# A two-stage sequence kernel on one core: LN2 to x1n rebuilt, xn turned by VectorE and DMAs, other work and banks moved

## The chip, the core and the metric

The kernel runs on one core of a Trainium2 chip. A core has five engines that each work through a queue of their own in order: TensorE (PE in the profile; its weight loads are PEld), VectorE (DVE), ScalarE (ACT), GpSimd (POOL) and SyncE (SP), which here only issues DMA transfers. They meet in semaphores alone. SBUF is the working memory of 128 partitions; TensorE writes into eight PSUM banks of 128 x 512 fp32, and VectorE and ScalarE read those. The metric is the device time in microseconds of one execution; less is better.

## What is computed

The input x has 2 sequences of 4096 tokens with 512 channels. Two stages follow each other, each between two layer norms (LN1 to LN4) and with a residual:

```python
def _layernorm(x, axis=-1, eps=1e-05):
    m = jnp.mean(x, axis=axis, keepdims=True)
    v = jnp.var(x, axis=axis, keepdims=True)
    return (x - m) / jnp.sqrt(v + eps)
...
        delta = jax.nn.softplus(jnp.einsum('btc,ch->bth', x, Wdelta) + bdelta)
        A_log = -jax.nn.softplus(A)
        A_bar_log = delta * A_log
        B_bar = delta * (jnp.einsum('btc,ch->bth', x, Wb) + bb)
        A_log_cum = jnp.clip(jnp.cumsum(A_bar_log, axis=1), -20.0, 20.0)
        A_log_cum_shifted = jnp.concatenate([jnp.zeros_like(A_log_cum[:, :1, :]), A_log_cum[:, :-1, :]], axis=1)
        B_shift = B_bar * jnp.exp(-A_log_cum_shifted)
        h = jnp.exp(A_log_cum) * jnp.cumsum(B_shift, axis=1)
        out = jnp.einsum('bth,hc->btc', h, Wc) + bc + jnp.einsum('btc,cd->btd', x, Wd) + bd
...
            xr = mu_r * x + (1.0 - mu_r) * x_prev
            xk = mu_k * x + (1.0 - mu_k) * x_prev
            r = jax.nn.sigmoid(jnp.einsum('btc,dc->btd', xr, W_r))
            k = jnp.einsum('btc,dc->btd', xk, W_k)
            k_act = jnp.square(jax.nn.relu(k))
            out = r * jnp.einsum('btc,dc->btd', k_act, W_v)
...
    x = x + _layernorm(_L0_attn_ref(_layernorm(x, axis=-1), ...
    x = x + _layernorm(_L0_ffn_ref(_layernorm(x, axis=-1), ...
```

## The kernel before

The tokens are cut into 16 tiles of 512, taken from the two sequences in turn; a tile has four blocks (`tb`) of 128 tokens. A product works on fp32 operands split into a high part (rounded, `_hi`) and the rest (`_lo`), and takes three matmuls: hi x hi, hi x lo, lo x hi (`three`, lines 221 to 227). Every engine runs `first()`, then `step(t)` for t = 1 to 15, and `last()`; steps 2 to 13 are a loop. The order within a step is written out by hand for each engine. In a step the first stage works on tile t and the second on tile u = t - 1.

TensorE's `step`: `proj` (z and b, 24 matmuls), `k_product` (four times 12), then for each block `att_x` and `att_h` (15 matmuls) and `t1`, which turns a block of the next tile's normed input xn by four transposes against `ident` (line 272). Then three `r_product`s, `t2` (line 284), which turns x1n of two blocks, the fourth `r_product`, two more `t2`, and four `v_product`s. The products of K and R share two banks, `kr0` and `kr1`: `r_product(u, 2)` waits until `sigmoid(u, 0)` on ScalarE has read `kr0`.

Around it: VectorE takes the statistics of LN1 (`ln1_stats`), makes the decay (`log_decay`), the scan (`recurrence`), squares relu(k) and takes its low half (`k_lo`), mixes a token with the one before it (`mix`, with ScalarE's `scale_prev`; once for K, once for R), takes the low halves (`mix_rest`, `xT_lo_block`), adds the bias to the att sum and takes LN2's statistics (`ln2_stats`), takes LN3's (`ln3_stats`), writes x1n (`x1n_block`), and gates V by the sigmoid with LN4's statistics (`gate`). ScalarE normalises (`xn_block`, `u2_block`, `u4_block`), rounds high halves (`xT_hi_block`, `mix_round`), and does relu and square (`k_square`), exp and log, and the sigmoids; the sigmoid and the exp need different tables, and each change is an `ACT_TABLE_LOAD`. GpSimd turns variances into factors (`scales`: add epsilon, power of -0.5, times mean, sign) in pairs of blocks, and adds the residuals (`x1_add`, `y_add`). LN2's path is: sum and statistics on VectorE, scales on GpSimd, `u2_block` on ScalarE, `x1_add` on GpSimd, LN3's statistics on VectorE, power on GpSimd, `x1n_block` on VectorE, `t2`. The z and b banks also serve att blocks 2 and 3 and their V products; hence `V_ORDER`, 2, 3, 0, 1.

## Time and profile before

| | |
|---|---|
| three runs, us | 959.98, 957.26, 960.74; median 959.98 |
| profiled execution, span, us | 957.2 |
| TensorE busy, us (share) | 918.3 (96%), 4160 matmuls |
| VectorE | 772.8 (81%), 1387 instructions |
| ScalarE | 549.1 (57%), 881 |
| GpSimd | 338.1 (35%), 532 |
| DMA | 39.35 MB, mean 41 GB/s |
| chain that ended last | PE 89%, DVE 6%, POOL 2%, ACT 1% |

Busy time counts an engine as working while an instruction is in it, so an engine at 96% can still be waiting for the inputs of a small part of its work; which engine sets the pace of one tile is seen in its timeline and in the list of waits. In the timelines a row's first number is its start in us from the span's start, the second its duration, "x2" two instructions in a row, and a bracket the idle time ahead of it with the engine that ended it. Matmuls overlap at their ends: their pace is the distance between starts.

### The profile page before, as it was taken

How to read it: one execution, taken by the hardware profiler on the slowest of the kernel's cores; microseconds unless marked ns; L12 is line 12 of the kernel's file. 1: busy time of each engine (PE TensorE's matmuls, PEld its weight loads, DVE VectorE, ACT ScalarE, POOL GpSimd, SP SyncE). 2: the span in 40 equal slices, each digit the busy share in tenths (PEclk: the TensorE clock that was granted, in tenths of full speed). 3: DMA queues.
4: the chain of work that ended last, by engine and by line, in shares of the span. 5: the costliest groups of instructions: out<-in, count | busy, mean ns of one | idle time of the engine just before them, and what ended most of it. 6: DMA issues, size and time to landing. Idle time of an engine off the chain costs nothing.

```text
span 957.2 us, 12735 instructions
## 1 busy us (share of the span) xinstructions
PE 918.3 (96%) x4160; PEld 744.4 (78%) x4160; DVE 772.8 (81%) x1387; ACT 549.1 (57%) x881; POOL 338.1 (35%) x532
## 2 busy tenths in 40 slices
PE   5669999999999999999999999999999999999995
PEld 4547788888888888888888888888888888888884
DVE  6879797896969879696997969789696978969673
ACT  4446574655656556575655657465565646555533
POOL 2541344423244442334433233442323444232404
...
DMA packets 18455, 39.35 MB, mean 41 GB/s; under 512 B 896, under 2 KB 896, under 8 KB 17920
## 3 DMA queue, kind: packets, MB, share of 16 engines
...
q8 instruction: 12, 0.20, 0.1%
...
## 4 chain that ended last, share of the span: by engine, by line
PE 89%; DVE 6%; POOL 2%; DVEq 1%; ACT 1%; issue 1%; DMA 0%; SPq 0%; POOLq 0%; ACTq 0%
PE kr L225 12%; PE kr L224 12%; PE kr L226 12%; PE av L224 6%; PE av L225 6%; PE av L226 6%; PE zb L224 5%; PE zb L226 5%; PE zb L225 5%; PE bb L225 5%; PE bb L226 5%; PE bb L224 4%; PE tr L284 3%; PE tr L272 3%; DVEq L595 1%; DVE x1n L681 1%
## 5 line engine op out<-in xcount | busy, mean ns | idle before, releaser
L842 POOL TENSOR_TENSOR smalls<-smalls 128x2 f32<-128x2 f32 (+2 forms) x116 | 39.5, 341 | 524.1 <-DVE smalls L596 524.1
L594 DVE BATCH_NORM_STATS2 smalls<-x 128x6 f32<-128x512 f32 x192 | 130.9, 682 | 25.3 <-POOL x L866 20.2
L657 DVE SCALAR_TENSOR_TENSOR mixf<-x1T,vecs,mixf 128x512 f32<-128x512 f32 x128 | 91.6, 746 | 48.6 <-ACT mixf L457 48.6
L464 ACT CAST mix_hi<-mixf 128x512 fp32r<-128x512 f32 x124 | 71.8, 616 | 69.4 <-DVE mixf L657 69.3
L224 PE MATMUL kr<-mix_hi,wk_hi 128*128 128x512 f32 x256 | 101.7, 397 | 3.6 <-issue 3.6
L225 PE MATMUL kr<-mix_lo,wk_hi 128*128 128x512 f32 x256 | 102.7, 401 | 0.0
L226 PE MATMUL kr<-mix_hi,wk_lo 128*128 128x512 f32 x256 | 101.1, 395 | 0.0
L224 PE MATMUL kr<-wr_hi,mix_hi 128*128 128x512 f32 x240 | 98.2, 409 | 0.0
L226 PE MATMUL kr<-wr_hi,mix_lo 128*128 128x512 f32 x240 | 95.5, 398 | 0.0
L225 PE MATMUL kr<-wr_lo,mix_hi 128*128 128x512 f32 x240 | 95.4, 397 | 0.0
L662 DVE TENSOR_TENSOR mix_lo<-mixf,mix_hi 128x512 fp32r<-128x512 f32 x124 | 83.8, 679 | 14.1 <-ACT mix_hi L464 14.0
L844 POOL TENSOR_TENSOR smalls<-smalls 128x2 f32<-128x2 f32 (+2 forms) x116 | 91.1, 785 | 9.1
L866 POOL TENSOR_TENSOR x<-x 128x512 f32<-128x512 f32 x64 | 84.8, 1345 | 23.0 <-ACT x L412 22.9
L877 POOL TENSOR_TENSOR x<-x,sig 128x512 f32<-128x512 f32 x60 | 77.8, 1316 | 32.0 <-ACT sig L412 32.0
L457 ACT ACTIVATE mixf<-x1T,smalls 128x512 f32<-128x512 f32 x128 | 83.5, 712 | 0.7 <-ACT x1T L449 0.2
L427 ACT CAST xT_hi<-tr 128x512 fp32r<-128x512 f32 x62 | 36.0, 586 | 82.3 <-PE tr L272 82.3
L681 DVE TENSOR_SCALAR x1n<-x,smalls 128x512 f32<-128x512 f32 x64 | 47.4, 783 | 35.5 <-POOL smalls L844 35.5
L439 ACT ACTIVATE sig<-kr 128x512 f32<-128x512 f32 x60 | 35.6, 593 | 57.4 <-PE kr L226 57.2
L407 ACT ACTIVATE relu<-kr 128x512 f32<-128x512 f32 x64 | 38.0, 594 | 49.1 <-PE kr L226 35.5
L596 DVE BATCH_NORM_AGGREGATE smalls<-smalls 128x2 f32<-128x6 f32 x256 | 46.6, 182 | 23.7 <-issue 0.5
L412 ACT ACTIVATE x<-x,smalls 128x512 f32<-128x512 f32 x64 | 48.6, 807 | 26.8 <-POOL smalls L850 26.8
L224 PEld LDWEIGHTS kr<-mix_hi,wk_hi 128*128 128x128 f32 x256 | 48.4, 189 | 16.4 <-issue 4.0
...
## 6 DMA issues: line engine op xcount, KB each, us to landing
x<-in_x_dram SPq DMA_DIRECT2D x15, 1024.0 KB, 5.0
out_dram<-x SPq DMA_DIRECT2D x15, 1024.0 KB, 4.3
...
x<-in_w_d_dram SPq DMA_DIRECT2D x1, 1024.0 KB, 6.5
x<-in_w_k_dram SPq DMA_DIRECT2D x1, 1024.0 KB, 11.3
sig<-in_w_r_dram SPq DMA_DIRECT2D x1, 1024.0 KB, 13.2
mixf<-in_w_v_dram SPq DMA_DIRECT2D x1, 1024.0 KB, 15.2
...
```

The costliest lines, as they stand in the source:

```text
L224: pe.matmul(dst, a_hi, b_hi, start=first and n == 0, stop=False)
L225: pe.matmul(dst, a_hi, b_lo, start=False, stop=False)
L226: mm = pe.matmul(dst, a_lo, b_hi, start=False, stop=last and n == len(pairs) - 1)
L457: nc.scalar.mul(mixf[:, c, :], x1T[:, c, 0:TILE], (nmu_r if for_r else nmu_k)[:, c:c + 1]).then_inc(prev_done, 1)
L464: nc.scalar.copy(mix_hi[:, c, :], mixf[:, c, :]).then_inc(mixhi_done, 1)
L594: v.bn_stats(stats[:, kind, tb % 2, :], in_ap).then_inc(bn, 1)
L657: v.scalar_tensor_tensor(mixf[:, c, :], x1T[:, c, 1:], mu, mixf[:, c, :], ALU.mult, ALU.add).then_inc(mixf_done, 1)
L662: v.tensor_tensor(lo[:, c, :], mixf[:, c, :], hi[:, c, :].bitcast(F32), ALU.subtract).then_inc(mix_split, 1)
L681: v.tensor_scalar(x1n[:, tb, :], x1[:, par, tb, :], mv[:, 2, tb, 0:1], rstd[:, 2, tb:tb + 1], ALU.subtract, ALU.mult).then_inc(x1n_done, 1)
L844: g.tensor_tensor(rstd[:, kind, s], vare[:, kind, s], mhalf[:, 0:blocks], ALU.pow).then_inc(rs[kind], 1)
L866: g.tensor_tensor(x1[:, par, tb, :], x1[:, par, tb, :], x[:, par, tb, :], ALU.add).then_inc(x1_done, 1)
L877: g.tensor_tensor(x1[:, par, tb, :], x1[:, par, tb, :], sig[:, tb, :], ALU.add).then_inc(y_done, 1)
```

## The change

- **Turning xn.** For tiles 2 to 15 `t1` goes. VectorE's `turn_xn` transposes each 32x32 square of xn in place (one instruction, 128 x 2048), and SP's `move_xT` moves the squares to their places in the new buffer `xTs` by 16 transfers of 32 partitions x 16 runs of 128 bytes. `xT_hi_block` and `xT_lo_block` read xTs.
- **LN2 to x1n.** x1 is made without LN2's mean: `att_add` on VectorE takes x1 = sum x rstd + x in one instruction and LN3's statistics after it; a constant per token does not matter to LN3. The missing shift (`shift`) goes into LN4's scales. `u2_block` and `x1_add` go. x1n is written by ScalarE (`x1n_block`); its scales are made block by block, with four instructions for each where the power alone was needed, for pairs.
- **Moved to GpSimd:** the four squares of relu(k) (`square`) and R's four low halves (`mix_lo_r`).
- **Banks.** z and b have their own, which `t2` shares; the att sums and V products have four (`av0` to `av3`), the V products go in order 0 to 3, and `t2` of blocks 2 and 3 stands behind `v_product(u, 0)`; all four `r_product`s stand together.
- **Smaller:** the multiplication by A joins the clip after the scan (one instruction less), b-bar takes cum's buffer, the first column of a mix is made apart (`mix_col0`), the low half of V's weights is split by GpSimd, the gates 2 and 3 come last in VectorE's step.

```diff
-        av_bank = [bank("av0"), bank("av1"), z_bank, b_bank]
-        tr_bank = [bank("tr0"), bank("tr1")]
-
-        def att_bank(t, tb):
-
-            return kr_bank[tb - 2] if isinstance(t, int) and t == 0 and tb >= 2 else av_bank[tb]
+        av_bank = [bank(f"av{tb}") for tb in range(TB)]
 
         def t1_bank(t, tb):
 
-            return kr_bank[tb - 2] if isinstance(t, int) and t == 0 and tb >= 2 else tr_bank[tb % 2]
+            return av_bank[tb] if t == 0 and tb >= 2 else kr_bank[tb % 2]
+
+        def t2_bank(t, tb):
+
+            return kr_bank[tb % 2] if isinstance(t, int) and t == 0 else (z_bank, b_bank)[tb % 2]
...
+            def move_xT(t):
+                sp.wait_ge(xn_turned, t - 1)
+                sp.wait_ge(xlo_done, 4 * t)
+                turned = xn[:, :, :].rearrange("p b (c k) -> p (b c) k", c=CH)
+                moved = xTs[:, :, :, :].rearrange("p b c k -> p (b c) k")
+                for g in range(QUADS):
+                    for q in range(QUADS):
+                        sp.dma_start(moved[q * Q:(q + 1) * Q, :, g * Q:(g + 1) * Q],
+                                     turned[g * Q:(g + 1) * Q, :, q * Q:(q + 1) * Q]).then_inc(s_xT, 16)
...
+            def step(t, par, j, more):
+                if after(t, 2):
+                    sp.wait_ge(y_done, 4 * t - 4)
+                    store_y(par, (j - 1) * TB)
+                if more:
+                    move_xT(t + 1)
+                if not (isinstance(t, int) and t >= NT - 2):
+                    sp.wait_ge(x1_done, 4 * t + 4)
+                    load_x(par, (j + 1) * TB)
...
-                    att(t, t1_next=more)
-                r_product(u, 0)
-                r_product(u, 1)
-                r_product(u, 2)
-                t2(t, 0, more)
-                t2(t, 1, more)
-                r_product(u, 3)
-                t2(t, 2, more)
-                t2(t, 3, more)
-                for tb in V_ORDER:
+                    for tb in range(2, TB):
+                        att_x(t, tb)
+                        att_h(t, tb)
+                    pe.wait_ge(s_krv_split, 3)
+                for tb in range(TB):
+                    r_product(u, tb)
+                t2(t, 0)
+                t2(t, 1)
+                v_product(u, 0)
+                t2(t, 2)
+                t2(t, 3)
+                for tb in range(1, TB):
                     v_product(u, tb)
 
...
             def xT_hi_block(t, tb):
-
-                act.wait_ge(t1_ready, 4 * t + tb + 1)
-                nc.scalar.copy(xT_hi[:, :, tb * P:(tb + 1) * P],
-                               t1_bank(t, tb)[:, :].rearrange("p (c k) -> p c k", c=CH)).then_inc(xhi_done, 1)
-
-            def u2_block(t, par, tb):
-                if tb % 2 == 0:
-                    act.wait_ge(nm[1], 2 * t + tb // 2 + 1)
-                normalise(x1[:, par, tb, :], x1[:, par, tb, :], 1, tb).then_inc(u2_done, 1)
+                if after(t, 2):
+                    if tb == 0:
+                        act.wait_ge(s_xT, MOVED * (t - 1))
+                    act.wait_ge(att_ready, 4 * (t - 1) + tb + 1)
+                    source = xTs[:, tb, :, :]
+                else:
+                    act.wait_ge(t1_ready, 4 * t + tb + 1)
+                    source = t1_bank(t, tb)[:, :].rearrange("p (c k) -> p c k", c=CH)
+                nc.scalar.copy(xT_hi[:, :, tb * P:(tb + 1) * P], source).then_inc(xhi_done, 1)
+
+            def x1n_block(t, par, tb):
+                act.wait_ge(nm[2], 4 * t + tb + 1)
+                normalise(x1n_tokens(tb), x1[:, par, tb, :].rearrange("p (c k) -> p c k", c=CH), 2, tb).then_inc(x1n_done, 1)
...
                     softplus_exp_log(t)
-                if not isinstance(t, int) or t >= 2:
-                    u4_block(t - 2, 0)
-                    u4_block(t - 2, 1)
+                    u4_block(t - 2, 2)
+                    u4_block(t - 2, 3)
                 k_square(u, 0)
                 scale_prev(u, 1, 0)
+                if after(t, 2):
+                    decay(t)
                 scale_prev(u, 1, 1)
                 k_square(u, 1)
-                if not isinstance(t, int) or t > 1:
-                    decay(t)
                 scale_prev(u, 1, 2)
                 scale_prev(u, 1, 3)
+                if more:
+                    xn_block(t + 1, 1 - par, 0)
                 k_square(u, 2)
                 if more:
-                    xn_block(t + 1, 0)
-                    xn_block(t + 1, 1)
+                    xn_block(t + 1, 1 - par, 1)
+                    xn_block(t + 1, 1 - par, 2)
                 k_square(u, 3)
-                mix_round(u, 1, 0)
-                mix_round(u, 1, 1)
+                if more:
+                    xn_block(t + 1, 1 - par, 3)
+                for c in range(CH):
+                    mix_round(u, 1, c)
+                x1n_block(t, par, 0)
+                x1n_block(t, par, 1)
                 if more:
                     xT_hi_block(t + 1, 0)
-                mix_round(u, 1, 2)
-                mix_round(u, 1, 3)
-                if more:
-                    xn_block(t + 1, 2)
+                x1n_block(t, par, 2)
+                if more:
                     xT_hi_block(t + 1, 1)
-                    xn_block(t + 1, 3)
+                sigmoid(u, 0)
+                x1n_block(t, par, 3)
+                sigmoid(u, 1)
+                if more:
                     xT_hi_block(t + 1, 2)
-                u2_block(t, par, 0)
-                u2_block(t, par, 1)
-                if more:
                     xT_hi_block(t + 1, 3)
-                sigmoid(u, 0)
-                u2_block(t, par, 2)
-                u2_block(t, par, 3)
-                sigmoid(u, 1)
                 sigmoid(u, 2)
-                x1T_block(t, par, 0)
-                x1T_block(t, par, 1)
                 sigmoid(u, 3)
-                x1T_block(t, par, 2)
-                x1T_block(t, par, 3)
+                for tb in range(TB):
+                    x1T_block(t, tb)
                 for c in range(CH):
                     scale_prev(t, 0, c)
                 for c in range(CH):
                     mix_round(t, 0, c)
-                if more:
-                    u4_block(u, 2)
-                    u4_block(u, 3)
+                u4_block(u, 0)
+                u4_block(u, 1)
...
+            def turn_xn(t):
+                dve.wait_ge(xn_done, 4 * t + 4)
+                xn_all = xn[:, :, :].rearrange("p b d -> p (b d)")
+                v.transpose(xn_all, xn_all).then_inc(xn_turned, 1)
...
+            def att_sum(t, par, j, tb):
+                n = 4 * t + tb
                 if tb == 0:
                     dve.wait_ge(s_stored[par], 16 * j)
-                dve.wait_ge(att_ready, 4 * t + tb + 1)
-                v.tensor_tensor(x1[:, par, tb, :], att_bank(t, tb)[:, :], bias[:, :], ALU.add).then_inc(summed, 1)
-                dve.wait_ge(summed, 4 * t + tb + 1)
-                norm_stats(1, tb, x1[:, par, tb, :], bn2, mv2, 4 * t + tb)
-
-            def ln3_stats(t, par, tb):
-                dve.wait_ge(x1_done, 4 * t + tb + 1)
-                norm_stats(2, tb, x1[:, par, tb, :], bn3, mv3, 4 * t + tb)
-
-            def x1n_block(t, par, tb):
+                dve.wait_ge(att_ready, n + 1)
+                v.tensor_tensor(x1[:, par, tb, :], av_bank[tb][:, :], bias[:, :], ALU.add).then_inc(summed, 1)
+                dve.wait_ge(summed, n + 1)
+                norm_stats(1, tb, x1[:, par, tb, :], n)
+
+            def att_add(t, par, tb):
+                n = 4 * t + tb
+                dve.wait_ge(rs[1], n + 1)
+                v.scalar_tensor_tensor(x1[:, par, tb, :], x1[:, par, tb, :], rstd[:, 1, tb:tb + 1], x[:, par, tb, :],
+                                       ALU.mult, ALU.add).then_inc(x1_done, 1)
+                dve.wait_ge(x1_done, n + 1)
+                norm_stats(2, tb, x1[:, par, tb, :], n)
+                if tb == TB - 1:
+                    v.scalar_tensor_tensor(shift[:, par, :], mv[:, 1, :, 0], -1.0, rstd[:, 1, :], ALU.mult, ALU.mult).then_inc(shift_done, 1)
...
+                att_sum(t, par, j, 0)
+                att_add(t, par, 0)
+                att_sum(t, par, j, 1)
+                att_sum(t, par, j, 2)
+                att_add(t, par, 1)
+                att_sum(t, par, j, 3)
+                att_add(t, par, 2)
+                att_add(t, par, 3)
+                if more:
+                    for tb in range(TB):
+                        xT_lo_block(t + 1, tb)
+                mix_col0(t, par, 0)
+                gate(u, 0)
                 mix(t, 0, 0)
-                for c in range(CH):
-                    if c < CH - 1:
-                        mix(t, 0, c + 1)
-                    mix_rest(t, 0, c)
-                    if more:
-                        gate(u, c)
+                mix(t, 0, 1)
+                mix_lo_k(t, 0)
+                mix(t, 0, 2)
+                mix_lo_k(t, 1)
+                gate(u, 1)
+                mix(t, 0, 3)
+                mix_lo_k(t, 2)
+                mix_lo_k(t, 3)
+                gate(u, 2)
+                gate(u, 3)
...
+            def square(u, f):
+                pool.wait_ge(kahi_done, 4 * u + f + 1)
+                g.tensor_tensor(relu[:, f % 2, :], relu[:, f % 2, :], relu[:, f % 2, :], ALU.mult).then_inc(sq_done, 1)
+
+            def mix_lo_r(u, c):
+                pool.wait_ge(mixhi_done, 8 * u + 4 + c + 1)
+                g.tensor_tensor(mix_lo[:, c, :], mixf[:, c, 0:TILE], mix_hi[:, c, :].bitcast(F32), ALU.subtract).then_inc(mixr_split, 1)
...
-                    scales(0, 0, TB, mv1, 4 * t + 8, t + 3)
-                x1_tile(t, par)
-                y_tile(t - 1, 1 - par)
+                u = t - 1
+                if more:
+                    scales(0, 0, TB, 4 * t + 8, t + 3)
+                for f in range(CH):
+                    square(u, f)
+                mix_lo_r(u, 0)
+                mix_lo_r(u, 1)
+                att_scale(t, 0)
+                mix_lo_r(u, 2)
+                x1n_scales(t, 0)
+                mix_lo_r(u, 3)
+                att_scale(t, 1)
+                att_scale(t, 2)
+                x1n_scales(t, 1)
+                att_scale(t, 3)
+                x1n_scales(t, 2)
+                x1n_scales(t, 3)
+                y_tile(u, 1 - par)
```

On ScalarE, in the middle of the loop's step, before (`x` is x1 here, L412 `u2_block` or `xn_block`, L439 the sigmoid):

```order
L432 ISA
L412 ACTIVATE x<-x,smalls 128x512 [waits ln2_scales]
L412 ACTIVATE x<-x,smalls 128x512
L426 REGISTER_ALU
L427 CAST xT_hi<-tr 128x4x128 [waits t1_ready]
L439 ACT_TABLE_LOAD [waits r_ready]
L439 ACTIVATE sig<-kr 128x512 [waits y_done]
L432 REGISTER_ALU
L412 ACTIVATE x<-x,smalls 128x512 [waits ln2_scales]
L412 ACTIVATE x<-x,smalls 128x512
L439 ACTIVATE sig<-kr 128x512 [waits r_ready] x2
```

ScalarE at the same place in the changed kernel (L409 to x1n is `x1n_block`, L429 `xT_hi_block`, L444 the sigmoid):

```order
L409 ACTIVATE x1n<-x,smalls 128x4x128 [waits ln3_scales]
L432 REGISTER_ALU
L409 ACTIVATE x1n<-x,smalls 128x4x128 [waits ln3_scales]
L423 REGISTER_ALU
L429 CAST xT_hi<-xTs 128x4x128 [waits att_ready,xT_moved]
L432 REGISTER_ALU
L409 ACTIVATE x1n<-x,smalls 128x4x128 [waits ln3_scales]
L429 CAST xT_hi<-xTs 128x4x128 [waits att_ready]
L444 ACT_TABLE_LOAD [waits r_ready]
L444 ACTIVATE sig<-kr 128x512 [waits y_done]
L432 REGISTER_ALU
```

The first sigmoid stood behind two `u2_block`s on LN2's scales; now it stands behind three `x1n_block`s on LN3's.

On GpSimd, in the same part of the step, before (L842 to L850 are LN2's scales, L866 `x1_add`):

```order
L842 TENSOR_TENSOR smalls<-smalls 128x2 [waits mv2]
L843 ISA
L844 TENSOR_TENSOR smalls<-smalls 128x2 [waits ln2_vare]
L848 TENSOR_TENSOR smalls<-smalls 128x2 [waits ln2_rstd]
L850 TENSOR_TENSOR smalls<-smalls 128x2 [waits ln2_mean_rstd]
L865 REGISTER_ALU
L866 TENSOR_TENSOR x<-x 128x512 [waits u2_done] x2
L841 REGISTER_ALU
L842 TENSOR_TENSOR smalls<-smalls 128x2 [waits mv2]
L843 REGISTER_ALU
L844 TENSOR_TENSOR smalls<-smalls 128x2 [waits ln2_vare]
L848 TENSOR_TENSOR smalls<-smalls 128x2 [waits ln2_rstd]
```

GpSimd at that place in the changed kernel (L865 is `mix_lo_r`, L828 and L830 epsilon and power):

```order
L865 TENSOR_TENSOR mix_lo<-mixf,mix_hi 128x512 [waits mix_hi_done]
L827 REGISTER_ALU
L828 TENSOR_TENSOR smalls<-smalls 128x1 [waits ln2_mean_var]
L830 TENSOR_TENSOR smalls<-smalls 128x1 [waits ln2_vare]
L864 REGISTER_ALU
L865 TENSOR_TENSOR mix_lo<-mixf,mix_hi 128x512 [waits mix_hi_done]
L828 TENSOR_TENSOR smalls<-smalls 128x1 [waits ln3_mean_var]
L830 TENSOR_TENSOR smalls<-smalls 128x1 [waits ln3_vare]
L836 TENSOR_TENSOR smalls<-smalls 128x1 [waits ln3_rstd]
L841 TENSOR_TENSOR smalls<-smalls 128x1 [waits ln3_mean_rstd]
L864 REGISTER_ALU
L865 TENSOR_TENSOR mix_lo<-mixf,mix_hi 128x512 [waits mix_hi_done]
```

The scales of LN2 and LN3 now alternate, block by block, with R's low halves, so a power for LN2 can stand behind a wait for LN3's statistics of an earlier block.

## Rows read from the trace of the kernel before

**Rows 1.** Waits of TensorE: engine line <- releaser: us in total, times, longest us

```profile
PE tr L272 <- DVE xT_lo L609: 2.0, 1, 2.0
```

**Rows 2.** Timeline of TensorE in one tile: start us, us, engine, line, operation

```profile
462.15 0.39 PE L224 MATMUL zb<-xT_hi,wdelta_hi 128*128 128x512 f32 x1
...
478.85 0.39 PE L224 MATMUL av<-wd_hi,xT_hi 128*128 128x512 f32 x1
...
482.11 0.40 PE L226 MATMUL av<-wc_hi,h_lo 128*128 128x512 f32 x1
...
483.01 0.40 PE L225 MATMUL av<-wd_lo,xT_hi 128*128 128x512 f32 x1
...
494.48 0.48 PE L224 MATMUL kr<-wr_hi,mix_hi 128*128 128x512 f32 x1
...
518.77 0.39 PE L224 MATMUL zb<-xT_hi,wdelta_hi 128*128 128x512 f32 x1
```

**Rows 3.** Timeline of ScalarE in the same tile, idle time before in brackets

```profile
470.65 0.60 ACT L407 ACTIVATE relu<-kr 128x512 f32<-128x512 f32 x1 [1.53 <-PE kr L226]
...
471.82 1.33 ACT L457 ACTIVATE mixf<-x1T,smalls 128x512 f32<-128x512 f32 x2
...
477.51 1.51 ACT L412 ACTIVATE xn<-x,smalls 128x512 f32<-128x512 f32 x2
...
497.60 1.28 ACT L439 ACT_TABLE_LOAD   x1 [2.26 <-PE kr L226]
498.89 0.60 ACT L439 ACTIVATE sig<-kr 128x512 f32<-128x512 f32 x1
```

**Rows 4.** Timeline of VectorE in the same tile

```profile
470.46 0.85 DVE L621 TENSOR_SCALAR soft<-delta,smalls 128x512 f32<-128x512 f32 x1
...
471.48 1.28 DVE L625 TENSOR_TENSOR_SCAN cum<-soft,cum 128x512 f32<-128x512 f32 x1
...
473.45 0.69 DVE L631 TENSOR_TENSOR soft<-cum 128x512 f32<-128x512 f32 x1
...
485.77 0.68 DVE L668 TENSOR_TENSOR x<-av,bias 128x512 f32<-128x512 f32 x1
...
487.39 0.69 DVE L609 TENSOR_TENSOR xT_lo<-tr,xT_hi 128x512 fp32r<-128x512 f32 x1
```

**Rows 5.** Timeline of GpSimd: two adds in a tile, scales at the end

```profile
493.31 2.54 POOL L866 TENSOR_TENSOR x<-x 128x512 f32<-128x512 f32 x2 [0.93 <-ACT x L412]
...
951.74 0.19 POOL L842 TENSOR_TENSOR smalls<-smalls 128x1 f32<-128x1 f32 x1 [0.47 <-DVE smalls L596]
...
952.97 0.19 POOL L850 TENSOR_TENSOR smalls<-smalls 128x1 f32<-128x1 f32 x1
```

**Rows 6.** Timelines of GpSimd and VectorE: a weight split, and both engines at 865

```profile
22.77 5.55 POOL L858 TENSOR_TENSOR wk_lo<-x,wk_hi 128x2048 fp32r<-128x2048 f32 x1 [12.98 <-ACT wk_hi L475]
...
865.17 3.47 POOL L877 TENSOR_TENSOR x<-x,sig 128x512 f32<-128x512 f32 x2 [0.93 <-ACT sig L412]
...
865.40 2.15 DVE L625 TENSOR_TENSOR_SCAN cum<-soft,cum 128x512 f32<-128x512 f32 x1
```

**Rows 7.** TensorE after a wait; a stretch: busy by engine, PEclk, DMA

```profile
95.65 0.97 PE L272 MATMUL tr<-ident,xn 128*128 128x128 f32 x4 [1.98 <-DVE xT_lo L609]
...
97.35 0.63 PE L226 MATMUL kr<-wr_hi,mix_lo 128*128 128x512 f32 x1
97.78 0.63 PE L224 MATMUL kr<-wr_hi,mix_hi 128*128 128x512 f32 x1
...
96.40:99.00 2.60, 2.60 (x8) 2.08 (x7) 2.06 (x5) 1.99 (x3) 1.67 (x3) 0.50 0.00 0
```

**Rows 8.** Issues on SP's queue; their sizes and us to landing

```profile
0.74 1.81 SPq L189 DMA_DIRECT2D x<-in_x_dram  x4
...
x<-in_x_dram SPq DMA_DIRECT2D x15, 1024.0 KB, 5.0
...
vecs<-in_vectors_dram SPq DMA_DIRECT2D x1, 5.5 KB, 3.6
```

474 lines of the change are left out of this document (221 added, 253 removed).

## The prediction, made before the change was run

> **What bounds the kernel now.** I read the busy shares first. TensorE is busy 918.3 of 957.2 us, VectorE 772.8, GpSimd 338.1 (the table above). Then the list of TensorE's waits: seven entries, the latest in time the 1.98 us that ended at 95.65 [rows 1, 7]; from there on TensorE never waits, so any matmul taken off it is worth its full time, until something else is late.
>
> Next the timeline of one steady tile [rows 2]. `proj` starts at 462.15 and again at 518.77: a period of 56.62 us. I call the first +0. The K products end and the att blocks begin at +16.7 (478.85; 72 matmuls in 16.70 us, 0.232 each). R's products begin at 494.48, +32.33.
>
> **What TensorE loses.** In tiles 2 to 15 the four `t1` groups go. One group of four transposes delays the matmuls: 482.11 to 483.01 is 0.90 us for two matmul steps of 0.232, so a group costs 0.44 us and a tile 1.74 [rows 2]. If nothing else were late, a period of 56.62 - 1.74 = 54.88 us, and 14 x 1.74 = 24.4 us off the time. The R products then start at +30.6 and, each being 12 x 0.234 = 2.8 us, `r_product(u, 2)` wants to start at +36.2.
>
> **What it must wait for.** `r_product(u, 2)` writes the bank that `sigmoid(u, 0)` reads. In the order of before that sigmoid follows two `u2_block`s; its table load starts at 497.60 and it is done at 499.49 (+37.3), before the third product wants the bank at 500.1 [rows 3]. In the new order it stands behind `x1n_block` 0, 1 and 2, and block 2 needs the statistics of x1 of block 2, which VectorE makes after the sum of att block 3. That is a chain from the end of the att blocks to the sigmoid, and I worked it out as follows.
>
> Load on ScalarE first. The step of the decay is ready at 473.45 + 0.69 = +12.0, less 0.85 for the removed multiplication by A, so +11.15 [rows 4]. From there ScalarE is a queue without gaps: decay 0.55, scale_prev 0.65 (two in 1.33), k_square 1.17 (relu at 470.65, next item 471.82), two scale_prev 1.3, xn 0.75, k_square 1.17, two xn 1.5, k_square 1.17, xn 0.8 [rows 3]. The last xn block is done at +20.2. (Before, the third and fourth xn stood behind the K squares and only a t1 group waited for each.)
>
> Now VectorE. `turn_xn` needs all four blocks. The trace has no such transpose of 2048 elements; the nearest rows are the two-input operations on 512 at 0.69 us, spaced 0.6 (4 x 0.6 = 2.4), and the scalar multiplication at 0.85 for 512 (3.4) [rows 4]. I take 2.4, since a transpose reads one input; 2.0 to 3.4 is the bound. It ends at +22.6. Then k_lo(3) 0.6, the sum and statistics of att block 0 1.62 (485.77 to 487.39 [rows 4]) at +24.8. GpSimd's epsilon and power for one block are the first two of four small operations that take 1.42 together (951.74 to 953.16); the last two are 0.19 each with their gaps, which leaves 0.9 [rows 5], +25.7. `att_add` 0 is one fused operation and statistics, 1.65, +27.4. Two more sums, +30.6. Meanwhile GpSimd, in its own order, does the third low half of R (1.27, half of 2.54 [rows 5]) to +27.0, waits for block 0's x1, makes its scales (1.42) to +28.8, the fourth low half to +30.1, and only then the power for block 1, +31.0. So VectorE waits there: `att_add` 1 +32.6, sum 3 +34.2, `att_add` 2 +35.9. GpSimd's scales of block 2 +37.3, ScalarE's x1n 2 +38.1, xT_hi 1 (0.6, a copy of the size of relu) +38.7, table load 1.28 and sigmoid 0.60 [rows 3] +40.6. `r_product(u, 2)` starts 40.6 - 36.2 = 4.4 us late, on a period of 54.9 + 4.4 = 59.3 us.
>
> The floor of this stall needs none of the early load: att block 3 ends at +30.6 whatever happens, and sum 3 (1.62), `att_add` 2 (1.65), scales (1.42), x1n (0.8), xT_hi (0.6), table load and sigmoid (1.9) are 8.0 us against the 5.6 of two R products. That leaves 2.3 us late, a period of 57.2 us.
>
> Two costs on top. **Blocking:** VectorE's scan with two inputs from SBUF takes 2.15 us at 865.40, and two GpSimd adds of 512 beside it 3.47 at 865.17 [rows 6], where two such adds take 2.54 [rows 5]; the scan at 471.48 takes 1.28 [rows 4]. One engine stands still while the other reads. The change moves eight operations of 1.27 us to GpSimd per tile (and takes four adds away) beside mix, k_lo and att_add, which all read two SBUF inputs. Each collision costs the chain 0 to 1.3 us, with two to four of them on it, 0 to 5 us in all; I take 2. That also covers the gates, two of which now close VectorE's step. **Clock:** after TensorE had waited 1.98 us at 93.7 its matmuls came 0.43 us apart (97.35, 97.78) at a granted clock of 0.50, the lower level of 1.2 GHz, in the 2.6 us that I asked for [rows 7]. Six matmuls at 0.43 for 0.23 lose 1.2 us. With 4 to 6 us of waiting in each tile I take one such loss per tile; bounds 0 and 2.
>
> So the period is 59.3 + 2.0 + 1.2 = 62.5 us, against 56.6: 5.9 us more in each of 14 steps (step 1 has the same stall), 83 us. The last step turns no tile, so ScalarE and VectorE are early and only the floor stands: about 3 us. At the start two weight splits of 2048 elements follow each other on GpSimd, where one takes 5.55 us [rows 6], and the first mix waits for both; VectorE is relieved of one. 0 to 6 us, I take 3. The span: 957.2 + 83 + 3 + 3 = 1046 us; the median of the runs is 2.8 above the profiled span, so **1049 us**.
>
> Of the rest: z and b in their own banks take waits away that ended nothing in the list of TensorE's waits (0 us). Fused `att_add`, x1n on ScalarE and y's shift change who works, and are in the chain above; the relief of VectorE (four squares, four low halves, four x1n) is real but shows only if it, and not the chain, is late.
>
> **The moves by DMA.** Sixteen transfers of 32 x 16 runs of 128 bytes stand in SP's queue behind `turn_xn`. Issuing costs 1.81 / 4 = 0.45 us each [rows 8], 7.2 us. Data: 512 packets for each of 16 DMA engines. A load of 1024 KB lands in 5.0 us; 5.5 KB in 128 short packets lands in 3.6 [rows 8], so short packets are not dear in themselves. Between hidden behind the issue and 5.0 us for each of the 16 (80 us) I take the first, the nearer row in kind: landed about 2 us after the last issue, +32. ScalarE asks for them at about +35, so they cost nothing up to 14 us after the turn; behind them on SP only a load of x waits, with much slack. The Trainium skill (VectorE: DVE Perf Modes, "The three transpose paths") warns that a plain DMA which transposes by strides is 19 times slower than one through the crossbar. Here the VectorE turns the 32x32 squares and the innermost run stays contiguous, so I give it little weight; by it, 19 x 5.0 = 95 us for each tile, the span would be past 2000 us.
>
> **Rivals.** A, *no blocking, no clock loss* (0.20): period 59.3, 14 x 2.7 + 6 = 44, 1004 us; for it, most steady rows show no collision. B, *only the floor* (0.06): 14 x 0.6 + 3, 970 us, if VectorE and GpSimd are much less late than I add up. C, *faster* (0.07): x1n block 2 reaches ScalarE within the two R products. It decides at 2.3 us less in the eight-microsecond chain from att block 3 on; then period 54.9, 957.2 - 24.4 + 3, 939 us. Against it: every link has a row. D, *in between* (0.05): a stall of 1.7 us gives back just what was gained, 958 to 962. E, *transfers late* (0.06): each us beyond 14 costs 14 us; at 30 us, 1049 + 14 x 16 = 1270. F, *strides dear* (0.02), as the sentence on the page says. The forecast has 0.54.
>
> **The numbers.** 1049 us. The range from 962 to 1110: below, it takes in A and B; above, 5 us of blocking and 2 of clock (14 x 3.8 more, 1102) and 0.6 for a dearer turn. Left out are C, D in part, E and F, 0.2. This kernel's measurement tells 0.5% from no change: faster 0.07, same 0.05, slower 0.88.
>
> **What would show it.** A wait of TensorE `kr` on ScalarE `sig` in each tile, 4 to 7 us in all; `sig` behind x1n on GpSimd's scales; a granted clock below 1 in steady stretches; GpSimd operations of 512 at a mean well over 1.3. Wrong if TensorE has no waits in a steady tile, if the wait is on xTs's DMAs, or if the sigmoid's table load starts within 1 us of its product.

## The result, and the profile after

The changed kernel takes **1117.06 us** (median of 4 runs, 1114.88 to 1118.63) where the kernel before takes 959.7 (957.26 to 960.74). The ratio is 1.1635, with a 95% interval of 1.1612 to 1.1658: slower by 16%. The forecast was 1049 us, and its range ended at 1110. Direction and place were forecast, the size was not: 157 us came where 89 were expected.

The head of the page of the changed kernel, with the busy time of each engine:

```profile
span 1116.5 us, 12650 instructions
PE 959.0 (86%) x3936; PEld 759.8 (68%) x3936; DVE 795.1 (71%) x1328; ACT 546.9 (49%) x849; POOL 492.5 (44%) x781
```

TensorE is no longer the bound: it is idle for 157 us. The list of its waits in the changed kernel (us in total, times, longest us), which answers to [rows 1], says for what:

```profile
PE kr L237 <- ACT sig L444: 54.9, 15, 4.5
PE kr L237 <- POOL mix_lo L865: 49.6, 14, 3.9
```

Two waits per tile. The timeline of TensorE over one steady tile of the changed kernel shows where they stand (start, duration, in brackets the idle time ahead and its releaser). The last row is where the next tile begins:

```profile
538.93 0.40 PE L237 MATMUL zb<-xT_hi,wdelta_hi 128*128 128x512 f32 x1
574.13 0.79 PE L237 MATMUL kr<-wr_hi,mix_hi 128*128 128x512 f32 x1 [3.74 <-POOL mix_lo L865]
585.48 0.50 PE L237 MATMUL kr<-wr_hi,mix_hi 128*128 128x512 f32 x1 [2.86 <-ACT sig L444]
...
605.68 0.40 PE L237 MATMUL zb<-xT_hi,wdelta_hi 128*128 128x512 f32 x1
```

The windows view of the same tile and of the 4.6 us behind the first wait (length; busy PE, PEld, DVE, ACT, POOL; granted clock; DMA share; GB/s):

```profile
538.93:605.68 66.75, 59.83 (x245) 47.35 (x244) 48.50 (x82) 33.78 (x54) 30.69 (x49) 0.92 0.19 47
573.90:578.50 4.60, 4.37 (x10) 3.47 (x11) 4.21 (x9) 0.48 (x1) 3.20 (x10) 0.50 0.56 86
```

This tile takes 66.75 us against 56.62 in [rows 2]. The first R product begins at +35.2, after a wait for R's low halves from GpSimd, the third at +46.6, after one for `sigmoid(u, 0)`. Behind the first wait matmuls run at a granted clock of 0.50, the lower level of 1.2 GHz. There is a second slow stretch behind the sigmoid's wait: from 587.13 to 590.12 seven matmuls come 0.43 us apart instead of 0.23, which loses 1.4 us.

Put together from the first z products of steady tiles, 13 tile lengths apart (122.39 and 858.53 before, 138.29 and 1005.40 after), the 159.3 us between the two spans are: 15.9 ahead of the first steady tile, 13 x (66.70 - 56.63) = 130.9 in the steady ones, and 12.4 behind the last start.

Why the sigmoid is late is read from VectorE backwards. The rows of VectorE in the same tile of the changed kernel:

```profile
552.96 0.69 DVE L641 TENSOR_TENSOR ka_lo<-relu,ka_hi 128x512 fp32r<-128x512 f32 x1 [0.51 <-POOL relu L861]
554.97 0.99 DVE L634 CAST h_hi<-delta 128x512 fp32r<-128x512 f32 x1
557.21 1.03 DVE L650 TENSOR_TENSOR mixf<-smalls 128x4 f32<-128x4 f32 x1
558.39 3.52 DVE L659 SCALAR_TENSOR_TENSOR mixf<-x1T,vecs,mixf 128x512 f32<-128x512 f32 x4
561.84 1.78 DVE L641 TENSOR_TENSOR ka_lo<-relu,ka_hi 128x512 fp32r<-128x512 f32 x1
563.54 2.30 DVE L596 STREAM_TRANSPOSE xn<-xn 128x2048 f32<-128x2048 f32 x1
568.95 1.57 DVE L677 SCALAR_TENSOR_TENSOR x<-x,smalls 128x512 f32<-128x512 f32 x1 [0.93 <-POOL smalls L830]
573.06 0.69 DVE L670 TENSOR_TENSOR x<-av,bias 128x512 f32<-128x512 f32 x1
```

And what GpSimd did beside them:

```profile
554.10 1.58 POOL L861 TENSOR_TENSOR relu<-relu 128x512 f32<-128x512 f32 x1 [1.17 <-ACT ka_hi L406]
557.18 1.04 POOL L861 TENSOR_TENSOR relu<-relu 128x512 f32<-128x512 f32 x1 [1.50 <-ACT ka_hi L406]
559.74 1.62 POOL L861 TENSOR_TENSOR relu<-relu 128x512 f32<-128x512 f32 x1 [1.52 <-ACT ka_hi L406]
561.33 3.44 POOL L865 TENSOR_TENSOR mix_lo<-mixf,mix_hi 128x512 fp32r<-128x512 f32 x2
568.88 1.10 POOL L865 TENSOR_TENSOR mix_lo<-mixf,mix_hi 128x512 fp32r<-128x512 f32 x1
572.91 1.09 POOL L865 TENSOR_TENSOR mix_lo<-mixf,mix_hi 128x512 fp32r<-128x512 f32 x1
```

A K low half takes 1.78 beside two of GpSimd's low halves (561.33 to 564.77); a mix column of 4 elements takes 1.03 beside a square and ends when the square does (558.24 and 558.22); `att_add` 0 takes 1.57 as a GpSimd low half starts 0.07 us before it. The other side pays too: two low halves in 3.44 where two adds of that size took 2.54 [rows 5] and one low half that starts ahead of VectorE's instruction takes 1.10. The turn starts at +24.6, where the forecast had ScalarE's last xn at +20.2 and VectorE free. Not every VectorE instruction is held up: the transpose (2.30, and 2.31 in e10 below) and the sum that reads a PSUM bank (0.69 at 573.06, beside a low half) keep their lengths. The Trainium skill (SBUF — State Buffer, "Who interferes with whom") says which ones contend: those with two SBUF inputs against a GpSimd instruction that reads SBUF, and those in a two-port mode. The lengthened rows with two SBUF inputs agree. `h_hi`, a cast with one input, takes 0.43 alone (in e10) and 0.99 here; the second clause would cover it, but no trace shows the mode of an instruction.

The end of the chain on ScalarE:

```profile
560.27 2.30 ACT L460 CAST mix_hi<-mixf 128x512 fp32r<-128x512 f32 x4
582.20 0.81 ACT L409 ACTIVATE x1n<-x,smalls 128x512 f32<-128x512 f32 x1 [2.85 <-POOL smalls L841]
583.54 1.28 ACT L444 ACT_TABLE_LOAD   x1
584.83 0.60 ACT L444 ACTIVATE sig<-kr 128x512 f32<-128x512 f32 x1
```

So x1n 2 starts at +43.3 (forecast +37.3) and the sigmoid is done at +46.5 (forecast +40.6).

### The profile page after: what moved, and what is told of

It is laid out like the page before. It is cut to its first block, busy times and chain, and to the rows that moved or that the text cites. A ratio compares the mean times of both kernels' runs of the same rounds, so it can differ in the third digit from the quotient of the medians.

```text
span 1116.5 us, 12650 instructions
## 1 busy us (share of the span) xinstructions
PE 959.0 (86%) x3936; PEld 759.8 (68%) x3936; DVE 795.1 (71%) x1328; ACT 546.9 (49%) x849; POOL 492.5 (44%) x781
## 4 chain that ended last, share of the span: by engine, by line
DVE 38%; POOL 20%; PE 19%; ACT 11%; issue 10%; DVEq 1%; DMA 0%; POOLq 0%; ACTq 0%; SPq 0%
DVE smalls L581 7%; POOL smalls L830 6%; DVE mixf L659 6%; DVE x L677 4%; PE kr L237 4%; DVE ka_lo L641 4%; POOL x L874 4%; POOL smalls L828 4%; PE kr L239 4%; PE kr L238 4%; DVE xn L596 3%; ACT mixf L455 2%; PE av L237 2%; DVE delta L631 2%; PE av L239 2%
## 5 line engine op out<-in xcount | busy, mean ns | idle before, releaser
L828 POOL TENSOR_TENSOR smalls<-smalls 128x1 f32<-128x1 f32 (+2 forms) x180 | 66.5, 370 | 481.1 <-DVE smalls L583 480.6
L237 PE MATMUL kr<-wr_hi,mix_hi 128*128 128x512 f32 x240 | 121.4, 506 | 113.3 <-ACT sig L444 54.9
L409 ACT ACTIVATE x1n<-x,smalls 128x512 f32<-128x512 f32 x64 | 51.9, 812 | 269.5 <-POOL smalls L841 269.5
L237 PEld LDWEIGHTS kr<-wr_hi,mix_hi 128*128 128x128 f32 x240 | 58.0, 241 | 139.8 <-ACT sig L444 61.4
L830 POOL TENSOR_TENSOR smalls<-smalls 128x1 f32<-128x1 f32 (+2 forms) x180 | 121.6, 676 | 14.1
L861 POOL TENSOR_TENSOR relu<-relu 128x512 f32<-128x512 f32 x60 | 78.0, 1300 | 62.3 <-ACT ka_hi L406 62.3
L237 PE MATMUL av<-wv_hi,ka_hi 128*128 128x512 f32 x256 | 103.5, 404 | 0.0
L237 PE MATMUL av<-wd_hi,xT_hi 128*128 128x512 f32 x256 | 101.7, 397 | 0.0
L238 PE MATMUL av<-wd_lo,xT_hi 128*128 128x512 f32 x256 | 101.4, 396 | 0.0
L239 PE MATMUL av<-wd_hi,xT_lo 128*128 128x512 f32 x256 | 101.1, 395 | 0.0
L239 PE MATMUL av<-wv_hi,ka_lo 128*128 128x512 f32 x256 | 101.0, 395 | 0.0
L238 PE MATMUL av<-wv_lo,ka_hi 128*128 128x512 f32 x256 | 100.9, 394 | 0.0
```

The lines of the kernel that those rows point to most:

```text
L237: pe.matmul(dst, a_hi, b_hi, start=first and n == 0, stop=False)
L238: pe.matmul(dst, a_hi, b_lo, start=False, stop=False)
L239: mm = pe.matmul(dst, a_lo, b_hi, start=False, stop=last and n == len(pairs) - 1)
L409: return nc.scalar.activation(out_ap, in_ap, ACT.Identity, bias=nmr[:, kind, tb:tb + 1], scale=rstd[:, kind, tb:tb + 1])
L828: g.tensor_tensor(vare[:, kind, s], mv[:, kind, s, 1], epsilon[:, 0:blocks], ALU.add).then_inc(ve[kind], 1)
L830: g.tensor_tensor(rstd[:, kind, s], vare[:, kind, s], mhalf[:, 0:blocks], ALU.pow).then_inc(rs[kind], 1)
```

## Experiments

**Theory.** The time of a tile is set by its *last* wait, the third R product's for `sigmoid(u, 0)`. That sigmoid hangs behind x1n block 2 by ScalarE's order alone. The wait at the first R product and the slow clock behind it are absorbed in the last one. **Rivals.** Each wait costs on its own; the slow clock itself costs what it loses; the work moved between VectorE and GpSimd, not the order, is what costs.

### e1: the sigmoid two steps earlier

```diff
                 x1n_block(t, par, 1)
+                sigmoid(u, 0)
                 if more:
                     xT_hi_block(t + 1, 0)
                 x1n_block(t, par, 2)
                 if more:
                     xT_hi_block(t + 1, 1)
-                sigmoid(u, 0)
```

> The changed kernel with one move on ScalarE: sigmoid(u, 0) stands right behind x1n_block(t, par, 1) instead of behind x1n_block 2. In the changed kernel TensorE waits twice in a tile: 3.7 us ahead of the first R product (for R's low halves from GpSimd) and 4.0 us ahead of the third (for that sigmoid, which ScalarE begins 1.3 us of table load after x1n_block 2). Theory, the order: the sigmoid ends at about 514.2 in the tile where it now ends at 518.9, the third product then follows the second without a wait at 515.2, and neither its wait (3.7) nor the slow-clock stretch behind it (1.2 to 1.8) is left: 5 us x 15 tiles, 1117 - 75 = 1040 (1020 to 1060); the wait at the first product stays at 3.7. Rival, the work: VectorE's chain, late through longer instructions, sets the end wherever the sigmoid stands, and the wait moves on to the second pair of turned x1n blocks: 1100 to 1120.

Measured 1043.34 us, ratio to the kernel before 1.0872 [1.0854, 1.0890]. One instruction's place is worth 74 us. In the list of waits of e1 the sigmoid falls from 54.9 to 7.6 us, and the low halves' wait stays as it was:

```profile
PE kr L237 <- POOL mix_lo L865: 49.7, 14, 3.9
PE kr L237 <- ACT sig L444: 7.6, 13, 0.9
```

### e2: R's low halves ahead of the scales

```diff
-                mix_lo_r(u, 0)
-                mix_lo_r(u, 1)
+                for c in range(CH):
+                    mix_lo_r(u, c)
                 att_scale(t, 0)
-                mix_lo_r(u, 2)
                 x1n_scales(t, 0)
-                mix_lo_r(u, 3)
                 att_scale(t, 1)
```

> The changed kernel with one move on GpSimd: all four low halves of R stand ahead of att_scale(t, 0), instead of two ahead and two between the scales. Two readings of the two waits in a tile. Rival, each wait costs its own: the 3.7 us ahead of the first R product and the slow clock behind it (1.8) go, 5.5 x 15 = 82, 1035. Theory, only the last wait of a tile sets the end: the first product starts 3.7 us sooner, but the third still waits for the sigmoid behind x1n_block 2, whose time comes from VectorE and the scales, so the wait ahead of the third grows from 4.0 to some 9 and the time stays: 1105 to 1125; as two GpSimd operations of 1.1 come ahead of att_scale(t, 0), which VectorE's att_add 0 awaits already by 0.9, it may even gain or lose 1 us a tile.

Measured 1110.31 us, ratio 1.1571 [1.1546, 1.1596]: a wait of 49.6 us in total has gone and 7 us were gained. Its time went over to the sigmoid's wait, in the list of waits of e2:

```profile
PE kr L237 <- ACT sig L444: 129.4, 15, 12.8
```

The rival by which each wait costs on its own, 1035 us, falls.

### e3: both orders

e2's edit, and `sigmoid(u, 0)` behind `x1n_block(t, par, 0)`.

> The changed kernel with both moves: all four low halves of R ahead of the scales on GpSimd, and sigmoid(u, 0) right behind x1n_block(t, par, 0) on ScalarE. Theory, the order of two queues is what the changed kernel loses by: the first product starts at +31.3 of the tile, the sigmoid is done at about +37, before the third product wants it at +38.5; no wait over 0.5 us is left in a tile, the granted clock goes back to 0.98 or more, and the tile takes what TensorE's instructions take, 54.9: 1117 - 14 x (66.4 - 54.9) = 956, less what the first and last tiles give, 930 to 965, so level with the kernel before or a little faster. Rival, the work: the slower VectorE instructions beside GpSimd keep x1n late, TensorE waits at its turns or for xT_lo: 1000 to 1060.

Measured 1058.06 us, ratio 1.1015 [1.0997, 1.1033]. Here my own expectation failed by 100 us. The timeline of TensorE in e3 has no wait at the first three R products, but one at the fourth:

```profile
489.96 0.79 PE L237 MATMUL kr<-wr_hi,mix_hi 128*128 128x512 f32 x1 [4.94 <-ACT sig L444]
```

I had looked at the bank of the third product only. The fourth needs `sigmoid(u, 1)`, which stood behind x1n block 3, one further step down the same chain.

### e4: the waits filled with work

```diff
+                pe.wait_ge(delta_done, t + 1)
                 for tb in range(TB):
+                    if tb % 2 == 0:
+                        idle_products(14 if tb == 0 else 20, z_bank)
                     r_product(u, tb)
```

`idle_products(n, bank)` is n matmuls of 512 columns that nothing reads.

> The changed kernel with TensorE kept at work in its two waits: 14 products of 512 columns into the free z bank ahead of the first R product and 20 ahead of the third (their results are used by nothing; the output is the same). The waits themselves stay. Theory: the slow clock at the first product (about 1.8 us lost in 4.5) is absorbed by the wait at the third, and only the stretch behind the third (some 1.2 to 1.8 us lost) delays the tile: 1117 - 15 x 1.5 = 1095 (1085 to 1100), granted clock above 0.97. Rival, every slow stretch is on the path: 160 us at half clock cost 80, so 1040. Second rival, the clock costs nothing here: 1117 or, where the fillers overrun the waits, a little more.

Measured 1095.29 us, ratio 1.1407 [1.1388, 1.1426]. The mean granted clock went from 0.929 to 0.986. By 2 x (1 - clock) x span, an estimate, that is 159 us at the lower level before and 31 after: 128 fewer, and half of that, 64 us, of matmul time saved. The time fell by 22 only, 1.45 for each of 15 tiles: what the stretch behind the last wait had lost. TensorE still waits 0.92 for the sigmoid in a steady tile, so the fillers did not overrun that wait. Slow clock ahead of a later wait is free here.

### e5: the second sigmoid too

```diff
                 x1n_block(t, par, 0)
+                sigmoid(u, 0)
                 x1n_block(t, par, 1)
+                sigmoid(u, 1)
                 ...
-                sigmoid(u, 0)
                 x1n_block(t, par, 3)
-                sigmoid(u, 1)
```

with e2's edit.

> The changed kernel with all four low halves of R ahead of the scales on GpSimd, as in e3, and on ScalarE sigmoid(u, 0) behind x1n_block 0 and sigmoid(u, 1) behind x1n_block 1. In e3 the third R product no longer waited, but the fourth did, 4.9 us, for sigmoid(u, 1), which stood behind x1n_block 3 (begun at 488.6, where the second R product had ended at 482.2). Theory, the order of ScalarE's queue alone is what is left: the fourth product follows the third at 485.2, the slow stretch behind the wait (4 matmuls of 0.79 to 0.58, some 1.4 us lost) goes too, a tile takes 61.9 - 6.5 = 55.4, and with 131.6 ahead of the steady tiles, 13 of them and some 105 behind, 131.6 + 720 + 105 = 957 (940 to 970), granted clock 0.98 or more. So about level with the kernel before: its tile is shorter by what the removed transposes took, its start longer by 9 us. Rival, there is a further wait close behind (turns of x1n_block 3, or mix_lo of K): 985 to 1040.

Measured 962.9 us, ratio 1.0025 [1.0015, 1.0035]. Order alone, with all the work where the change put it, gives back 154 of the 157 us. A tile now takes 56.2. So the rival by which the moved work, and not the order, costs the 157 us falls too. The longest wait left in its steady tiles, in the timeline of TensorE in e5, is one for a PSUM bank that ScalarE copies out late (another, for relu, is 0.28):

```profile
511.55 0.63 PE L290 MATMUL zb<-ident,x1n 128*128 128x128 f32 x4 [0.71 <-ACT x1T L437]
```

### e6 and e7: one move given back to VectorE, in the changed kernel's own order

```diff
             def k_lo(u, f):
-                dve.wait_ge(sq_done, 4 * u + f + 1)
+                dve.wait_ge(kahi_done, 4 * u + f + 1)
+                v.tensor_tensor(relu[:, f % 2, :], relu[:, f % 2, :], relu[:, f % 2, :], ALU.mult).then_inc(sq_done, 1)
+                dve.wait_ge(sq_done, 4 * u + f + 1)
```

GpSimd's four `square`s go.

> The changed kernel with the four squares of a tile given back to VectorE (0.68 each) and nothing else. Theory, instructions of VectorE are held up while GpSimd works: in a tile h_hi takes 0.99 where it took 0.43, the first mix column, the four mixes and the third k_lo some 2.7 more than by themselves; with the squares gone from GpSimd that is 3.5 us less, against 2.7 more of squares, and VectorE no longer waits for GpSimd's relu (0.5): 1.3 us a tile sooner, 1117 - 20 = 1097 (1080 to 1115). Rival, the hold-ups are small against the work moved: 2.7 a tile later, 1117 + 40 = 1157. Second rival, the sigmoid's place alone sets the time: 1117.

e6: 1113.74 us, ratio 1.1597 [1.1580, 1.1614], 3 us below the changed kernel. Work given back and hold-ups saved nearly cancel; my sum was 1 us a tile too good, since the third `k_lo`, which I counted as freed, still takes 1.68 beside GpSimd's low halves. The time alone does not separate this from the second rival (1117), but the rows do: `h_hi` takes 0.43 again, the mix column 0.16 and the mixes 2.74, and the four squares take their place.

In e7 VectorE makes R's low halves, two ahead of `turn_xn` and two behind `k_lo(u, 3)`.

> The changed kernel with R's four low halves given back to VectorE (0.69 each; two ahead of turn_xn, two behind k_lo 3) and nothing else. The wait at the first R product goes, as in e2. Theory, the last wait sets the end and it hangs on VectorE's chain to x1n_block 2: 2.8 us more of work there, 1.1 less in k_lo 2 and 0.8 less in att_add 0, which GpSimd's low halves held up, so 0.9 a tile later, 1117 + 13 = 1130 (1115 to 1145). Rival, the wait at the first product is a cost of its own: 1117 - 55 = 1062. In e2 the first wait went and the time fell by 7 only.

e7: 1126.61 us, ratio 1.1740 [1.1723, 1.1757]. The first wait is gone, the sigmoid's rises to 143.5 in all, and the kernel is 10 us slower: the last wait decides again.

### e10: GpSimd's eight long operations cut to one column

```diff
-                g.tensor_tensor(relu[:, f % 2, :], relu[:, f % 2, :], relu[:, f % 2, :], ALU.mult)
+                g.tensor_tensor(relu[:, f % 2, 0:1], relu[:, f % 2, 0:1], relu[:, f % 2, 0:1], ALU.mult)
...
-                g.tensor_tensor(mix_lo[:, c, :], mixf[:, c, 0:TILE], mix_hi[:, c, :].bitcast(F32), ALU.subtract)
+                g.tensor_tensor(mix_lo[:, c, 0:1], mixf[:, c, 0:1], mix_hi[:, c, 0:1].bitcast(F32), ALU.subtract)
```

This kernel leaves out 511 of 512 columns of these operations, so its output is not the reference's.

> The changed kernel in its own order, with GpSimd's four squares and four low halves of R cut to one column of 512 each; the rest of these tensors is left as it was, so K's and R's products are not the reference's. All instructions, waits and queues stay. It tells the hold-ups of VectorE by GpSimd from VectorE's own queue. Theory, hold-ups: of a tile's VectorE chain h_hi loses 0.56, the first mix column 0.86, the four mixes 0.7, k_lo 2 1.1, att_add 0 0.8, together 4.0 which go, and 0.5 at the first wait for a square; the turn of xn then starts with ScalarE's last xn, 3.1 sooner, and the third R product some 4 to 5 sooner: 1117 - 15 x 4.5 = 1050 (1035 to 1065). The wait at the first R product goes, the one at the third stays at about 5. Rival, VectorE's own queue is what is late and the hold-ups are slack: 1095 to 1117.

Measured 1059.49 us, ratio 1.1038 [1.1022, 1.1054]. The rows of VectorE in e10, in the tile that begins at 509.05, have their own lengths again:

```profile
524.49 0.43 DVE L634 CAST h_hi<-delta 128x512 fp32r<-128x512 f32 x1
526.16 0.16 DVE L650 TENSOR_TENSOR mixf<-smalls 128x4 f32<-128x4 f32 x1
526.46 2.74 DVE L659 SCALAR_TENSOR_TENSOR mixf<-x1T,vecs,mixf 128x512 f32<-128x512 f32 x4
529.12 0.68 DVE L641 TENSOR_TENSOR ka_lo<-relu,ka_hi 128x512 fp32r<-128x512 f32 x1
530.51 2.31 DVE L596 STREAM_TRANSPOSE xn<-xn 128x2048 f32<-128x2048 f32 x1 [0.71 <-ACT xn L409]
535.93 0.75 DVE L677 SCALAR_TENSOR_TENSOR x<-x,smalls 128x512 f32<-128x512 f32 x1 [0.93 <-POOL smalls L830]
```

The turn waits for ScalarE now, and begins at +21.5 instead of +24.6. The sigmoid is done at +42.4 (550.81 + 0.60) instead of +46.5: the hold-ups are worth 4.1 us in this tile, and the whole time falls by 57.6, 3.8 for each of 15. e10 also takes away the 0.51 for which the first `k_lo` waited for its square, but the rows that were lengthened ahead of the turn give 3.3 us without it, which is more than the 3.1 by which the turn moved before ScalarE held it. Even without these hold-ups TensorE waits 5.4 for the sigmoid, since the order is unchanged. GpSimd's scales of block 2 in e10 take 2.4 us, from the statistics, done at 545.8, to x1n at 548.18, in which two of the operations take three times the 0.19 of a like one, though all are of one column:

```profile
545.72 0.72 DVE L677 SCALAR_TENSOR_TENSOR x<-x,smalls 128x512 f32<-128x512 f32 x1
545.88 0.60 POOL L828 TENSOR_TENSOR smalls<-smalls 128x1 f32<-128x1 f32 x1 [0.41 <-DVE smalls L583]
546.57 0.54 POOL L830 TENSOR_TENSOR smalls<-smalls 128x1 f32<-128x1 f32 x1
547.18 0.19 POOL L836 TENSOR_TENSOR smalls<-smalls 128x1 f32<-128x1 f32 x1
547.41 0.69 DVE L605 TENSOR_TENSOR xT_lo<-xTs,xT_hi 128x512 fp32r<-128x512 f32 x1
547.45 0.69 POOL L841 TENSOR_TENSOR smalls<-smalls 128x1 f32<-128x1 f32 x1
```

Both of the long ones start just behind an instruction of VectorE with two SBUF inputs, and end with it or soon after. The same two rows are as long in the changed kernel (0.60 at 579.90, 0.70 at 581.47). So VectorE holds up GpSimd's scales too, by 0.9 us on the chain, and e10, which shortens GpSimd's operations and not VectorE's, does not take this away.

### e9: what is left

```diff
+                x1T_block(t, 0)
+                x1T_block(t, 1)
                 sigmoid(u, 2)
                 sigmoid(u, 3)
-                for tb in range(TB):
-                    x1T_block(t, tb)
+                x1T_block(t, 2)
+                x1T_block(t, 3)
```

on e5, and after the last tile each K square behind the mix that precedes it, instead of all four behind the mixes.

> The kernel e5 with two more moves: on ScalarE the first two copies of x1T stand ahead of sigmoid(u, 2) and (u, 3), since TensorE's third x1n turn waits 0.71 for them in every steady tile of e5; and after the last tile VectorE takes each K square between the mixes, as in the kernel before, instead of all four behind them, which holds the last R products for 4.2 us and leaves some 2 us of slow clock. Theory: 0.7 x 14 = 10 and 6 at the end, 963 - 16 = 947 (943 to 955), so faster than the kernel before by about 1.3 %. Rival, the next wait is as near (relu 0.28, the sums): 955 to 963.

Measured 956.44 us, ratio 0.9967 [0.9955, 0.9979]: the fastest of all, though by 0.3% only, which is within what I called no change and in the range of the rival, not of the theory. A steady tile takes 55.8, the shortest seen, against 56.63 before. My 947 was too low by 9. Part of the 0.7 turned into a longer wait for relu, in the timeline of TensorE in e9, and the edit at the end only exchanged a wait of 4.2 for one of 4.9:

```profile
473.63 0.50 PE L237 MATMUL kr<-mix_hi,wk_hi 128*128 128x512 f32 x1 [0.67 <-ACT relu L404]
921.22 0.79 PE L237 MATMUL kr<-wr_hi,xT_hi 128*128 128x512 f32 x1 [4.86 <-DVE xT_lo L815]
```

What is left against the kernel before stands at the ends: the first steady tile begins 1.9 us later (124.25) and the stretch behind the last start is 5.8 longer.

### e8 and e11: what the removed transposes were worth

```diff
+                pe.wait_ge(delta_done, t + 1)
                 for tb in range(TB):
+                    unused_turns(1)
                     r_product(u, tb)
```

`unused_turns(1)` is four transposes of the identity into the z bank, which is free there.

> The kernel e5 with 16 transposes of 128 x 128 a tile added on TensorE, four ahead of each R product, into the free z bank; nothing uses what they write. They stand for the 16 transposes of xn that the changed kernel took away from TensorE. If e5 has no waits left, they cost their pitch, 16 x 0.109 = 1.74 a tile, 15 tiles: 26 us over e5. Rival, if a wait of another engine still sets e5's tile, they are hidden in it: 0 to 10 us over e5.

> The kernel e9 with the same 16 unused transposes a tile as in e8. In e8 they cost 13.6 where 26 was expected, which I put down to e5's waits of 0.7 and 0.3 a tile, in which they were hidden. Theory: e9 has no such wait but relu's 0.28, so they cost (1.74 - 0.3) x 15 = 22 (18 to 27) over e9. Rival, they are cheaper in themselves than their 0.109: 10 to 15 over e9.

e8: 976.46 us (1.0176 [1.0161, 1.0191]), 13.6 over e5. e11: 977.05 us (1.0182 [1.0168, 1.0197]), 20.6 over e9, or 1.37 a tile. e8's transposes had filled e5's wait for x1T, which is not in its list any more, and the two kernels with the transposes are equally fast. In e11 TensorE's wait for relu shrinks, in the lists of waits of e9 and of e11:

```profile
PE kr L237 <- ACT relu L404: 8.5, 13, 0.9
PE kr L237 <- ACT relu L411: 2.3, 9, 0.4
```

These 6.2 us and the 20.6 make 26.8, close to 15 x 1.74 = 26, so the rival by which a transpose is cheaper than its pitch falls. So the transposes are worth their time once nothing else is late. With as many transposes as the kernel before, e11's steady tile takes 57.1 against 56.6, and its time is 17 us longer: apart from the transposes, the rest of the change taken together gains nothing even in this order.

### e12: both moves to GpSimd undone, in the good order

e9 with e6's and e7's edits.

> The kernel e9 with the squares (0.68 x 4) and R's low halves (0.69 x 4) of every tile back on VectorE, so GpSimd keeps what it had before the change. It asks whether these two moves earn anything once the queues are in order. VectorE gets 5.5 us more work a tile and loses 4.0 of hold-ups and 0.5 of waiting. Theory: its chain is 1 us later, sigmoid(u, 0) and (u, 1) had 0.9 and 0.3 us to spare in e5, so 0.5 us a tile appears as a wait: e9 + 8 (0 to +20). Rival, the moves do pay, as the change means: e9 + 30 to + 60. Second rival, GpSimd's hold-ups cost more than the work moved: below e9.

Measured 973.08 us, ratio 1.0136 [1.0122, 1.0151]: 17 over e9, inside the range of the theory but twice its 8. The list of waits of TensorE in e12 has the sigmoids again:

```profile
PE kr L237 <- ACT sig L444: 10.6, 27, 2.6
PE kr L237 <- ACT relu L404: 10.2, 12, 1.1
```

So the moves to GpSimd earn about 1.1 us for each of 15 tiles (1.4 in the steady ones, 55.8 against 57.2) in a good order, in spite of the hold-ups. That holds against this one placement of the work in VectorE's queue; others were not run.

## Why the prediction was right and where it was wrong

- **The bound passes from TensorE to a chain that ends in `sigmoid(u, 0)`: right.** The wait is the one named, behind x1n on GpSimd's scales. e1 shows that its place in ScalarE's queue is the cause: 74 us for one move. The wait is 54.9 / 15 = 3.7 us a tile, just under the 4 to 7 that I named as a sign.
- **TensorE's own saving: right, but unseen.** The forecast was 54.9 us a tile with nothing else late. e9 comes to 55.8 with 0.7 of wait. Sixteen transposes a tile are worth 1.37 each tile in e11, where 0.4 more are hidden in a wait, against my 1.74.
- **Blocking, "I take 2": this step failed.** e10 puts VectorE's hold-ups at 4.1 us a tile, inside the bounds of 0 to 5 but twice my value; with the 0.9 by which VectorE holds up GpSimd's scales it is 5.0, my upper bound. I had counted two to four collisions by the one collision that the trace shows [rows 6]. The chain met five: `h_hi`, the mix column, the mixes, k_lo 2 and att_add 0. I had also left VectorE's queue out of the first half of the chain: I let the turn wait for ScalarE alone (+20.2), and it was VectorE's k_lo 2 that was late (+24.6).
- **The chain's other stamps: 1.8 too early, and this step failed too.** e10, without GpSimd's long operations, still ends at +42.4 and not +40.6. Of that 0.8 is there by att_add 2, as the last xn ends at +21.4, and 1.0 is the scales of block 2: 2.4 where I took the 1.42 of a single block that stood alone [rows 5]. 0.9 of this is again blocking, which I had priced for VectorE's instructions and not for GpSimd's small ones.
- **Clock, 1.2 a tile: right in size.** e4 gives 1.45. There were two slow stretches in a tile and not one, but the first is absorbed.
- **No wait at the first R product: missed, and free.** I had the fourth low half at +30.1 and the product wanting it at +30.6, half a microsecond to spare, and the chain was 4 to 5 late. e2 shows that this wait of 3.7 costs 0.5 a tile.
- **The steady sum.** The third R product at +46.6, and 20.2 us from there to the next tile. Forecast: +42.6 with my blocking, and 19.9. So nearly the whole miss in the tile is in the chain: 2.1 of hold-ups and 1.8 of stamps. With the mean tile of 66.70 for 62.5 it is 4.2 x 13 = 55 of the 70 us.
- **The ends: 16 us short.** The start cost 15.9 with its one stalled step, where I had 3 + 5.9. The tail cost 12.4 where I had 3: step 15 has both waits (1.5 and 4.5), and the last R products then wait 4.2 for relu, behind squares that VectorE makes after all its mixes, with slow clock after each.
- **The moves by DMA: right that they cost nothing, wrong in their slack.** The issue queue and the landing time in the changed kernel:

```profile
565.96 10.74 SPq L197 DMA_DIRECT2D xTs<-xn  x16
xTs<-xn SPq DMA_DIRECT2D x224, 64.0 KB, 2.3
```

  Sixteen issues take 10.7 us, not 7.2, and the last lands at about 578.5, an estimate from its issue and the 2.3. ScalarE asks at 578.7. That is 0.2 us of slack and not 14; in e3 and e10 ScalarE waits for them, 0.4 a tile on average, but the next block's scales come later still. The warning of the Trainium skill (VectorE: DVE Perf Modes, "The three transpose paths") did not show: 2.3 us to landing. Why these issues are slower than the 0.45 of [rows 8] stays open.
- **Range.** Hold-ups, clock and a dearer turn were varied up to their bounds, the chain's other stamps and the ends were not. Either of them, 27 us and 16 us, is more than the 7 by which the time lies outside.
